# Where the layer-norm statistics of a four-layer graph network are taken, and the order of layer one's work on TensorE

## The edit

1. The statistics and factors of L0's output: six groups (`EARLY`) are still done in L0, one in every second turn; groups 6 and 7 are done in L1's turns 1 and 3 and groups 8 to 15 in its turns 4 to 11.
2. Those of L1's output: groups 0 and 1 in L1's turns 12 and 13, the other 14 inside L2, in positions 2 and 3 of each pair of groups.
3. In L0, TensorE's order becomes: rows, transposed softmax, first half of the projection, scores, transposed tokens, second half of the projection, attend. ScalarE takes the results in the matching order, and VectorE takes the maxima ahead of elu.
4. The norm's small tiles and semaphores now live for the whole kernel, and a filler tile grows from 16 to 48 columns.

```diff
+EARLY = 6
+def over_pairs(eng, body, peel, end=G):
+    for g in range(peel):
+        body(g, g % 2, g // 2)
+    with eng.Fori(peel // 2, (G - peel) // 2) as j:
+        for p in range(2):
+            body(j * 2 + p, p, j)
+    for g in range(G - peel, end):
+        body(g, g % 2, g // 2)
...
         def out_statistics(dve, g):
-            dve.wait_ge(x_ready, g + 1)
+            dve.wait_ge(x_ready, G if isinstance(g, int) and g == G - 1 else G - 1)
... # L0, TensorE
-            def project(g, p):
+            def project(g, p, half):
...
-                for b in range(GB):
+                for b in (2 * half, 2 * half + 1):
...
             def body(g, p):
                 if exists(g + 1):
                     token_rows(g + 1, 1 - p)
-                if exists(g + 2):
-                    turn_tokens(g + 2, p)
...
                 turn_probs(pe, g)
                 if exists(g + 1):
+                    project(g + 1, 1 - p, 0)
                     scores(g + 1)
-                    project(g + 1, 1 - p)
+                if exists(g + 2):
+                    turn_tokens(g + 2, p)
+                if exists(g + 1):
+                    project(g + 1, 1 - p, 1)
                 attend(pe, g, p)
... # L0, ScalarE
                 if exists(g + 1):
                     take_rows(g + 1)
+                take_probT(act, g)
+                if not isinstance(g, int) or g > 0:
+                    elu_exp(act, g - 1)
+                if exists(g + 1):
+                    take_scores(g + 1)
                 if exists(g + 2):
                     take_hT(g + 2, p)
                 if exists(g + 1):
-                    take_scores(g + 1)
-                if not isinstance(g, int) or g > 0:
-                    elu_exp(act, g - 1)
-                take_probT(act, g)
+                    take_hw(g + 1, 1 - p, (0,))
+                    probs(g + 1)
+                    take_hw(g + 1, 1 - p, (1,))
                 if exists(g + 3):
                     norm(g + 3, 1 - p)
                 elif g + 3 - G < 2:
                     next_norm(g + 3 - G)
-                if exists(g + 1):
-                    take_hw(g + 1, 1 - p)
-                    probs(g + 1)
... # L0, GpSimd
-                if not isinstance(g, int) or 0 < g < G - 1:
-                    norm_factors(pool, c, norm_out, g - 1)
+                if p == 0 and (not isinstance(j, int) or 0 < j <= EARLY):
+                    norm_factors(pool, c, norm_out, j - 1)
... # L0, VectorE
                 if exists(g + 1):
                     mask_scores(g + 1)
+                    maxima(g + 1)
                 if not isinstance(g, int) or g > 0:
                     elu(dve, g - 1)
-                if exists(g + 1):
-                    maxima(g + 1)
-                if not isinstance(g, int) or g > 0:
                     residual(dve, g - 1)
...
-                if not isinstance(g, int) or g > 0:
-                    dve.wait_ge(x_ready, g)
-                    norm_statistics(dve, c, norm_out, g - 1)
+                early = p == 0 and (not isinstance(j, int) or 0 < j <= EARLY)
+                if early:
+                    dve.wait_ge(x_ready, j)
+                    norm_statistics(dve, c, norm_out, j - 1)
...
-                if not isinstance(g, int) or g > 0:
-                    norm_moments(dve, c, norm_out, g - 1)
+                if early:
+                    norm_moments(dve, c, norm_out, j - 1)
... # L1, GpSimd
                 if isinstance(g, int) and g in (2, 4):
-                    norm_factors(pool, c, behind.norm, G - 3 + g // 2)
-                if not isinstance(g, int) or g > 0:
-                    norm_factors(pool, c, norm, g - 1)
+                    norm_factors(pool, c, behind.norm, EARLY - 1 + g // 2)
+                if not isinstance(g, int) or 5 <= g <= G - 4:
+                    norm_factors(pool, c, behind.norm, g + 3)
+                if isinstance(g, int) and g in (G - 3, G - 2):
+                    norm_factors(pool, c, norm, g - (G - 3))
             over_groups(pool, body, peel=6)
-            norm_factors(pool, c, norm, G - 1)
... # L1, VectorE
-                dve.wait_ge(x_ready, g * 2 + 2)
-                norm_statistics(dve, c, norm, g)
-                norm_moments(dve, c, norm, g)
                 if isinstance(g, int) and g in (1, 3):
-                    behind.out_statistics(dve, G - 2 + g // 2)
+                    behind.out_statistics(dve, EARLY + g // 2)
+                if not isinstance(g, int) or 4 <= g <= G - 5:
+                    behind.out_statistics(dve, g + 4)
+                if isinstance(g, int) and g in (G - 4, G - 3):
+                    dve.wait_ge(x_ready, g * 2 + 2)
+                    norm_statistics(dve, c, norm, g - (G - 4))
+                    norm_moments(dve, c, norm, g - (G - 4))
... # L2, ScalarE
-                if isinstance(j, int) and j == 0:
-                    act.wait_ge(behind.norm.factors_ready, 2)
+                act.wait_ge(behind.norm.factors_ready, g + 1)
...
-                if isinstance(j, int) and j == 0 and pos == 0:
-                    act.wait_ge(behind.norm.factors_ready, G)
... # L2, GpSimd
-            with pool.Fori(0, G - 1) as g:
-                norm_factors(pool, c, norm, g)
+            def pair(j):
+                last = isinstance(j, int) and j == PAIRS - 1
+                if not isinstance(j, int) or j > 0:
+                    norm_factors(pool, c, norm, j * 2 - 1)
+                if not last:
+                    norm_factors(pool, c, behind.norm, j * 2 + 2)
+                    norm_factors(pool, c, behind.norm, j * 2 + 3)
+                norm_factors(pool, c, norm, j * 2)
... # L2, VectorE
+                if pos in (2, 3) and not (isinstance(j, int) and j == PAIRS - 1):
+                    dve.wait_ge(behind.x_ready, G * 2)
+                    norm_statistics(dve, c, behind.norm, 2 * j + pos)
+                    norm_moments(dve, c, behind.norm, 2 * j + pos)
```

More of the change, by code:

```diff
@@ L196, in layer0 @@
         biases = 4 + len(b_raw)
-        norm_in, norm_out = Norm(nc, ctx, c.kept, "l0_in_"), Norm(nc, ctx, c.kept, "l0_out_")
+        norm_in, norm_out = Norm(nc, ctx, c.kept, "l0_in_"), c.norm1
         pT = gth.banks
@@ L413, in tensor_program @@
             scores(0)
-            project(0, 0)
+            project(0, 0, 0)
+            project(0, 0, 1)
             turn_tokens(1, 1)
@@ L444, in take_scores, with take_hw @@
                 act.mul(leak[:].rearrange("p a b -> p (a b)"), pS[:], 0.2).then_inc(leak_ready, 1)
-            def take_hw(g, p):
+            def take_hw(g, p, halves):
                 need(act, o_ready, (g - 1) * 2)
                 need(act, bhw_ready, g - 1)
-                for k in range(2):
+                for k in halves:
                     act.wait_ge(w_ready, g * 2 + k + 1)
@@ L512, in scalar_program @@
             take_hT(1, 1)
-            take_hw(0, 0)
+            take_hw(0, 0, (0, 1))
             take_weights()
@@ L524, in scale_hw, with body @@
                                    ).then_inc(bhw_ready, 1)
-            def body(g, p):
+            def body(g, p, j):
                 pool.wait_ge(u_ready, g * GB + GB)
@@ L556, in gpsimd_program @@
             scale_hw(0, 0)
-            over_groups(pool, body, peel=PEEL)
+            over_pairs(pool, body, peel=PEEL)
         def vector_program(dve):
@@ L645, in vector_program @@
             low_weights()
-            over_groups(dve, body, peel=PEEL, end=G - 1)
+            over_pairs(dve, body, peel=PEEL, end=G - 1)
         programs = Programs(sync_program, tensor_program, scalar_program, gpsimd_program, vector_program)
@@ L679, in layer1 @@
         yT = [[sb(f"yT_{n}{p}", [128, C, TOK], F32R) for n in ("hi", "lo")] for p in range(2)]
-        norm = Norm(nc, ctx, c.kept, "l1_")
+        norm = c.norm2
         pY = [gth.banks, [bank(f"pY1{k}") for k in range(C)]]
@@ L850, in vector_program @@
             behind.combine(dve, G - 1, 1)
-            over_groups(dve, body, peel=4)
+            over_pairs(dve, body, peel=4)
         programs = Programs(None, tensor_program, scalar_program, gpsimd_program, vector_program)
@@ L1174, in gpsimd_program @@
         def gpsimd_program(pool):
-            with pool.Fori(0, G - 1) as g:
-                norm_factors(pool, c, norm, g)
+            def pair(j):
[6 more added lines that the diff above has]
+                norm_factors(pool, c, norm, j * 2)
+            pair(0)
+            with pool.Fori(1, PAIRS - 1) as j:
+                pair(j)
+            pair(PAIRS - 1)
         def vector_program(dve):
@@ L1745, in build @@
         c.bz, c.br, c.bh, c.bq, c.bk, c.bv = (sb(n, [128, C]) for n in ("bz", "br", "bh", "bq", "bk", "bv"))
-        sb("lead_streams", [128, 16])
+        c.norm1, c.norm2 = Norm(nc, ctx, ctx, "l1_in_"), Norm(nc, ctx, ctx, "l2_in_")
+        sb("lead_streams", [128, 48])
         c.v = sb("v", [128, GB, D])
```

## The program it belongs to

```python
h = relu(layernorm(x, axis=-1));  x = x + L0(h)   # x is 64 x 128 x 256, float32
h = relu(layernorm(x, axis=-1));  x = x + L1(h)
h = relu(layernorm(x, axis=-1));  x = x + L2(h)
h = relu(layernorm(x, axis=-1));  x = x + L3(h)
# layernorm: (x - mean) / sqrt(var + 1e-5), over the 256 features of a token
# L0, graph attention: h = x@W; e = leaky_relu(s1_i + s2_j) * adj; elu(softmax(e) @ h + beta*h)
# L1: (adj @ x) @ weight + bias
# L2, gated graph network: three steps of two gathers, the gates z, r (sigmoid), hv (tanh)
# L3: masked attention with 8 heads
```

## The kernel as it stood

| | before |
|---|---|
| median of 3 runs | 1438.95 us (1438.0 to 1439.0) |
| profiled execution: its own time | 1442.46 us |
| profiled execution: span | 1440.7 us |
| PE busy | 1400.9 us, 97% |
| DVE busy | 1072.9 us, 74% |
| ACT busy | 977.4 us, 68% |
| POOL busy | 472.7 us, 33% |

### One profiled run, no edit

The page is one execution under the profiler, slowest core; times in us unless marked ns, Lnnn a source line. Parts: engine busy times, 40 slices in busy tenths (PEclk is TensorE's granted clock), DMA queues, the critical chain, the costliest instruction groups (busy, mean ns, idle before and its releaser), DMA issues.

```text
span 1440.7 us, 27904 instructions
## 1 busy us (share of the span) xinstructions
PE 1400.9 (97%) x9653; PEld 1191.8 (83%) x9653; DVE 1072.9 (74%) x2017; ACT 977.4 (68%) x1826; POOL 472.7 (33%) x495
## 2 busy tenths in 40 slices
PE   7999999999999999999999999999998999999998
PEld 5666689888888888888888888888887888888887
DVE  4899878865666766757766667657568898898896
ACT  5888876555655665656566565666557888888886
POOL 2699888700000100100000001001014665656554
PEclk9999999999999999999999999999999999999999
DMA  9100000000000000000000000000000000000001
GB/s 315 38 0 0 0 1 0 1 1 0 1 0 1 0 0 0 0 0 0 0 0 0 0 0 0 0 0 1 1 1 9 23 22 29 22 22 29 22 22 38
DMA packets 23088, 21.66 MB, mean 15 GB/s; under 512 B 3328, under 2 KB 22144, under 8 KB 23040
## 3 DMA queue, kind: packets, MB, share of 16 engines
q1 hardware_dynamic: 23040, 21.05, 4.5%
HBM read 12.66 MB, written 8.39 MB: 15 GB/s over the span
## 4 chain that ended last, share of the span: by engine, by line
PE 60%; issue 15%; POOL 14%; DVE 7%; ACT 2%; DMA 1%; POOLq 1%; DVEq 0%; SPq 0%; ACTq 0%
PE l_pH L978 18%; PE l_pR L978 18%; PE l_pZ L978 9%; POOL l_logit L1588 7%; PE l_pT L1020 6%; PE l_pT L988 3%; POOL x_stream L1607 2%; PE l_pW L363 2%; POOL rstd L148 1%; DVE l_stats L127 1%; POOL l_low L530 1%; DVE x_stream L837 1%; PE l_pT L1003 1%; DVE l_yT_lo L808 1%; PE l_pS L346 1%
## 5 line engine op out<-in xcount | busy, mean ns | idle before, releaser
L145 POOL TENSOR_TENSOR l_ve<-l_mv,eps 128x4 f32<-128x4 f32 x32 | 15.9, 497 | 749.1 <-DVE l_mv L137 749.0
L1192 DVE TENSOR_TENSOR l_aT_lo<-l_pT,l_aT_hi 128x512 fp32r<-128x512 f32 x94 | 63.6, 690 | 120.8 <-ACT l_aT_hi L1108 120.8
L1588 POOL TENSOR_TENSOR l_logit<-l_logit,l_top 128x512 f32<-128x512 f32 x124 | 127.7, 1040 | 58.1 <-DVE l_top L1641 51.7
L1636 DVE TENSOR_TENSOR l_logit<-l_pS,mask 128x512 f32<-128x512 f32 x128 | 84.7, 683 | 41.4 <-PE l_pS L1375 41.3
L1200 DVE TENSOR_TENSOR l_d<-l_hv,l_hT 128x1024 f32<-128x1024 f32 x48 | 59.2, 1234 | 74.4 <-ACT l_hv L1118 73.9
L1118 ACT ACTIVATE l_hv<-l_pH,bh 128x512 f32<-128x512 f32 x96 | 66.2, 689 | 68.2 <-PE l_pH L978 68.2
L1124 ACT ACTIVATE l_hT_hi<-l_hT 128x512 fp32r<-128x512 f32 x64 | 39.5, 633 | 103.3 <-DVE l_hT L1208 103.3
L1522 ACT ACTIVATE l_prob<-l_logit 128x512 f32<-128x512 f32 x128 | 80.5, 630 | 30.6 <-POOL l_logit L1588 27.2
L1020 PEld LDWEIGHTS l_pT<-adjT,l_nat 128*128 128x128 f32 x752 | 90.0, 191 | 7.0 <-issue 4.5
L1108 ACT ACTIVATE l_aT_hi<-l_pT 128x512 fp32r<-128x512 f32 x94 | 54.2, 592 | 59.6 <-PE l_pT L1020 59.6
L1020 PE MATMUL l_pT<-adjT,l_nat 128*128 128x128 f32 x752 | 92.1, 275 | 1.4 <-DVE l_hT_lo L1185 1.4
(11 more groups left out here) (259 smaller groups left out, 4560.6 us busy)
## 6 DMA issues: line engine op xcount, KB each, us to landing
x_stream<-in_x SPq DMA_DIRECT2D x16, 512.0 KB, 8.8
out<-x_stream SPq DMA_DIRECT2D x32, 256.0 KB, 2.2
l_raw_w<-in_L_gnn_w_w SPq DMA_DIRECT2D x3, 512.0 KB, 6.0
l_raw_u<-in_L_gnn_u_w SPq DMA_DIRECT2D x2, 256.0 KB, 7.0
l_u<-in_L_gnn_a SPq DMA_DIRECT2D x1, 256.0 KB, 4.7
W<-in_L_gnn_W SPq DMA_DIRECT2D x1, 256.0 KB, 5.8
l_L_gnn_weight<-in_L_gnn_weight SPq DMA_DIRECT2D x1, 256.0 KB, 8.9
l_L_gnn_Wq<-in_L_gnn_Wq SPq DMA_DIRECT2D x1, 256.0 KB, 5.9
```

The lines of the kernel that those rows point to most:

```text
L1192: dve.tensor_tensor(aT[1][:, k, :], pT[k][:], aT[0][:, k, :].bitcast(F32), ALU.subtract).then_inc(a_lo_ready, 1)
L1588: pool.tensor_tensor(logit[:, r], logit[:, r], bcast(top[:, r], N), ALU.subtract).then_inc(shifted, 1)
L1636: dve.tensor_tensor(logit[:, r], pS[r][:].rearrange("p (m n) -> p m n", n=N), bcast_mid(c.mask[:], M), ALU.add).then_inc(masked, 1)
```

## Expected

The prediction took TensorE (97% busy) to bound the kernel, leaving only idle time and low clock to win. L0 5, L1 5.6 and L1's end 1 us, L2 costing none, sum to 11.6 us less: 1427 us, range 1419 to 1436.

## Timing with the edit

The kernel now needs 0.84% more time.

| | before | after |
|---|---|---|
| median | 1438.47 us (4 runs) | 1450.88 us (1449.46 to 1451.34, 4 runs) |
| ratio, 95% interval | | 1.0084 (1.0068 to 1.0100) |
| profiled execution: span | 1440.7 us | 1449.5 us |

The kernel became slower by 12.4 us. The prediction of 1427 us missed, and with it its range and its direction.

A forecast was written before the change was run, and what follows sets the result against it.

The forecast's parts named there:

- the term of L0: L0: statistics packets leave VectorE and TensorE's waits for score rows are covered; 5 us less.
- VectorE stops being the bound; TensorE is then the next: L0: nine of fifteen packets leave, about 20 of VectorE's 140 us; TensorE's idle share then limits the gain, taken as 5 us.
- The half projection put ahead of the scores covers just those: L0: half a projection ahead of the scores fills TensorE's 4.6 us of waits for score rows, within the 5 us.
- the strongest way to the other side: L0: ScalarE's order lengthens the ring 1 us in 15 turns; L2: 0.5 us per pair; about 1445 us; slower: 0.06.
- TensorE's waits for the low half of the tokens: L1, around 205 to 225 us: two waits for gathered tokens should go, 4.6 us less.
- the low clock: L1, around 205 to 225 us, granted clock 0.83: some 1 us won along with the waits.
- 1 at the end: End of L1: the last turns lose their statistics packets, about 1 us less at the handover.
- L2: L2: 14 packets, 31 us over 790, fit into VectorE's 74.4 us of idle waits for the tanh; cost none.

## Looking back

### Why the prediction was wrong

**Main cause.** ScalarE's new order in L0 takes a group's scores only after the exponential of elu for the group before. In the changed kernel that exponential waits for a 2.77 us minimum on GpSimd, which waits for VectorE's combine, and VectorE's next combine is reached only past work that needs those scores. This closes a ring of one turn: 11.95 us a turn where it was 10.36, and L0 13.3 us longer. With only these two ScalarE operations swapped back, the changed kernel took 1432.22 us instead of 1450.88, and the turn 10.45 us. The same swap put into the kernel before, alone, took it from 1438.84 to 1453.34 us and a turn to 11.52 us. So the order alone brings a loss of this size, and taking it out removes it. The sum of the prediction held nothing for it: the term of L0 was 5 us less and measured 13.3 more.

**"VectorE stops being the bound; TensorE is then the next", worth 5 us in L0: failed in its size.** The prediction took VectorE's 19.64 busy us of 20 as the bound of an L0 turn. A packet is here the statistics of one group on VectorE (2.2 us) with the factors on GpSimd; the change takes eight of fourteen out of L0, where the prediction counted nine of fifteen. With the statistics handed on and all orders as before, the turn stayed at 10.37 us and L0 was 2.5 us shorter. VectorE's part of the packets was not on the chain of waits of before, but for some 0.3 us near 103 us. From 74 to 95 us that chain was minimum, factors, ScalarE's norm, rows, scores, multiply, elu, residual, combine, two turns in 20.4 us. From 105 to 147 us it ran along GpSimd alone, with the output's factors on it, but taking those out did not shorten the turn either: with the statistics alone moved, the chain went through TensorE and the score rows instead, two turns in 20.6 us. So TensorE was the next, as the prediction said, but rings of nearly the same length stood side by side, and to shorten one of them gave nothing. The Trainium skill, in "Perfetto Trace Analysis", section "Identifying the Most-Contended Engine", says that the engine of highest occupancy is the most contended one and is to be optimized first (TensorE's headroom is judged there by other measures). Here VectorE had an occupancy of 98% (19.64 us of 20); it was relieved by 2.2 us in eight turns, and the turn did not move.

**Part of VectorE's busy time was waiting.** VectorE's residual showed 2.4 us; with GpSimd's product of beta and hw cut from 1024 to 16 columns in the kernel before it took 1.21, and the turn fell to 9.81 us. So the turn of before was not TensorE's alone: 0.55 us of it came from that product, by its block of VectorE or by its own 1.9 us on GpSimd, which the run does not separate.

**"The half projection put ahead of the scores covers just those" waits: wrong.** With that order in place and ScalarE's swap undone, TensorE waited 5.1 us for the score rows between 75 and 165 us, against 3.0 before and 2.6 with the statistics moved and TensorE's old order, and the kernel, at 1432.22 us, was no faster than with TensorE's old order (1432.19 us). The 5 us forecast for L0 were, with the statistics handed on alone, 2.5 (L1 began at 185.5 instead of 188.0 us); in the changed kernel L0 lost 13.3.

**ScalarE's new order, put at nothing in the sum: this is the step that failed and turned the sign.** The prediction named that order as the strongest way to the other side, through other operations than the one that did it (softmax ahead of the norm, the halves of hw), at 1 us in each L0 turn, with 0.5 us per pair in L2 on top, 1445 us in all, and gave "slower" 0.06. It gave no reason for leaving it out of the sum. A turn became 1.59 us longer, and swapping the exponential and the scores back took 1.50 us off; the packets in L2 cost nothing. The pair stands in the diff: a wait placed ahead of an operation that another engine needs is a new edge between engines, and here the edges close to a ring.

**L1: the size came out with the statistics moved alone, in part by luck.** Forecast were 4.6 us from TensorE's waits for the low half of the tokens, 1 from the low clock and 1 at the end, 6.6 together. With the hand-over alone L1 took 85.9 us against 92.2, 6.3 less. But the waits fell from 4.6 to 1.9 us only, 2.7 less. The low clock gave more than was forecast: before, the granted clock was 0.83 from 208 to 228 us, with the hand-over it was 1.00 throughout, and TensorE's busy time in L1 fell from 84.8 to 81.2 us for the same matmuls. From the last gathers to L2's first gate it was 15.6 us and then 15.4, so the 1 us at the end is not to be seen there. In the changed kernel L1 was 4.3 us shorter, with 2.9 us of those waits left; what took the other 2 us is not shown.

**L2: right.** Fourteen packets were added there at no cost: 792.7 us after, 793.0 before. VectorE's idle time before the operation that takes the tanh went from 74.4 to 47.5 us, 26.9 less for the packets' estimated 31. VectorE's idle time took most of them in.

**What the change was worth.** Its first two parts alone, the statistics handed on, gave 1432.19 us, -0.50%. The whole change ended 18.7 us above that, and undoing the one swap on ScalarE gives all of it back: 1432.22 us.

**VectorE's maxima ahead of elu** cost a further part while the exponential stands in front: put back alone in the changed kernel, 1445.94 us, 4.9 less. Whether they cost anything without the exponential in front was not run by itself; the swap alone, with them in front, stands within 0.03 us of the run that has the old order of all three engines, so that a cost beyond the spread of the runs, 2 to 3 us, would have shown.

### What to carry to other kernels

A busy share of 98% doesn't make an engine the bound: follow the chain of waits over several periods of the steady loop, ask whether the work to be removed stands on it, and then which ring is the next and how much shorter it is. When operations are reordered on an in-order engine, write down for each pair that changes places what the first now waits for and who waits for the second, and add up the cycle through all engines; if it comes out longer than the present period, that is the new period. Split a change that moves both work and order into two, since a good half can hide behind a bad one.

### What the runs showed of the hardware

GpSimd's product and VectorE's operations with two inputs in SBUF hardly overlap here; the one issued later ends as if it had waited for the earlier. In the kernel after, GpSimd's product ran from 114.43 to 116.32 us, and VectorE's mask product, started at 114.96, ended at 116.87: 0.55 us after the other's end, for an operation that takes 0.69 when alone. In the kernel before, the elu operation was first (120.43 to 121.65), GpSimd's product of 1.89 us took 2.87 and ended 1.74 us after it, and then the residual, 1.21 us alone, ended 1.09 us after that. With the product cut to 16 columns all of them went back to 0.69 and 1.21 us. The Trainium skill states this in "SBUF — State Buffer", section "Who interferes with whom": a VectorE instruction with two SBUF inputs contends with a GpSimd instruction that reads SBUF, the shared port pair is an exclusive lock, and the order of issue decides who blocks. This case's traces agree. What they add is the price in a loop: the same 1.9 us product cost a turn 0.55 us in the kernel before (its own time on GpSimd included) and 1.13 in the changed one.

TensorE's granted clock was lower where TensorE had more to wait for. From 110 to 155 us it was 1.00 before and 0.92 after, so for a part of the stretch after the lower of its two levels, 1.2 instead of 2.4 GHz, with TensorE busy 40.23 us of 45 instead of 43.26:

```profile
110.00:155.00 45.00, 40.23 (x180) 28.27 (x180) 35.40 (x82) 32.12 (x76) 28.83 (x32) 0.92 0.00 0
```

TensorE stands outside the ring of the turn, so this is a consequence of the loss and not shown to be a part of it; with the swap undone the same stretch had 0.96 at a turn of 10.45 us. TensorE's busy time over the stretch does not order the clock: it was 43.39 us at that 0.96, 43.34 us at 1.00 with the statistics moved alone, and 41.91 us at 0.98 in the changed kernel with GpSimd's product cut short.
